# One block, and the expert tiles of graphs 0 to 4 ahead of graph 7

**Profiler page.** The page is one execution under the profiler, slowest core; times in us unless marked ns, Lnnn a source line. Parts: engine busy times, 40 slices in busy tenths (PEclk is TensorE's granted clock), DMA queues, the critical chain, the costliest instruction groups (busy, mean ns, idle before and its releaser), DMA issues. The chain is left out here.

```text
span 790.5 us, 12453 instructions
## 1 busy us (share of the span) xinstructions
PE 660.0 (83%) x3549; PEld 550.9 (70%) x3549; DVE 616.0 (78%) x1426; ACT 388.6 (49%) x676; POOL 385.8 (49%) x380
## 2 busy tenths in 40 slices
PE   3899999999999999999999863898889979997000
PEld 2677788787787887887887652787789868886000
DVE  4578878978879879889787855799899969999211
ACT  2236355374373373473553432776677746775000
POOL 3014132365554663664664734320447761677764
PEclk9999999999999999999999985999999989999555
DMA  9215504124132241241143313244746695575422
GB/s 299 103 54 175 173 27 160 41 82 145 60 127 81 74 153 45 70 175 47 50 147 97 105 43 102 79 141 134 219 146 191 182 261 161 167 208 168 117 73 60
DMA packets 62050, 97.64 MB, mean 124 GB/s; under 512 B 7689, under 2 KB 33951, under 8 KB 61983
## 3 DMA queue, kind: packets, MB, share of 16 engines
q1 hardware_dynamic: 42032, 74.21, 28.6%
q0 software_dynamic: 8192, 16.79, 7.9%
q10 hardware_dynamic: 11758, 5.84, 2.7%
HBM read 63.26 MB, written 33.55 MB: 122 GB/s over the span
## 5 line engine op out<-in xcount | busy, mean ns | idle before, releaser
L202 POOL DMA_INDIRECT sorted_x<-xr,rows_now x128 | 135.5, 1059 | 82.5 <-DVEq L329 46.3
L1226 POOL DMA_INDIRECT got<-sorted_y,y_rows x128 | 127.5, 996 | 72.2 <-issue 39.4
L711 POOL TENSOR_TENSOR zh<-zt,hT 128x512 f32<-128x512 f32 x48 | 63.2, 1316 | 189.6 <-ACT zt L802 189.6
L986 PE MATMUL bank<-A,hN_hi 128*128 128x512 f32 x384 | 154.7, 403 | 0.0
L986 PE MATMUL bank<-A,hN_lo 128*128 128x512 f32 x384 | 151.4, 394 | 0.0
L1435 PE MATMUL bank<-A,g_hi 128*128 x424 | 104.2, 284 | 1.0 <-DVE g_lo L1345 1.0
L1435 PE MATMUL bank<-A,g_lo 128*128 x424 | 103.7, 282 | 0.0
L790 ACT ACTIVATE ag_hi<-bank 128x512 fp32r<-128x512 f32 x48 | 28.6, 596 | 115.0 <-PE bank L986 114.9
L1435 PEld LDWEIGHTS bank<-A,g_hi 128*128 128x128 f32 x424 | 81.1, 191 | 5.4 <-issue 2.9
L986 PEld LDWEIGHTS bank<-A,hN_hi 128*128 128x128 f32 x384 | 72.6, 189 | 17.4 <-DVE hN_lo L876 2.0
L1419 PE MATMUL bank<-xT_hi,w 128*128 128x512 f32 x212 | 83.4, 434 | 0.0
(11 more groups left out here) (179 smaller groups left out, 1449.2 us busy)
## 6 DMA issues: line engine op xcount, KB each, us to landing
stage<-in_adj_dram SPq DMA_DIRECT2D x64, 512.0 KB, 4.0
xg<-sorted_x SPq DMA_DIRECT2D x53, 256.0 KB
sorted_y<-yo SPq DMA_DIRECT2D x53, 256.0 KB, 2.4
sorted_x<-zeros SPq DMA_DIRECT2D x27, 256.0 KB
out_dram<-fo ACTq DMA_DIRECT2D x8, 512.0 KB
sorted_x<-xr,rows_now POOLq DMA_INDIRECT x128
got<-sorted_y,y_rows POOLq DMA_INDIRECT x128
x<-in_x_dram ACTq DMA_DIRECT2D x2, 512.0 KB, 7.7
```

The costliest lines, as they stand in the source:

```text
L202: self.nc.gpsimd.indirect_dma_start(out=self.sorted_x[round_of(b)], out_offset=bass.IndirectOffsetOnAxis(ap=self.rows_now[:, t, k:k + 1].b ...
L711: nc.gpsimd.tensor_tensor(zh[c][:, :], zt[c][:, :], hidden(l, hT)[:, c, :], ALU.mult).then_inc(zh_done, 1)
L986: ins = nc.tensor.matmul(AG[c][:, :], h[:, t, :], A[g][:, t, CH * c:CH * c + CH], start=(t == 0 and h is hidden(l, hN_hi)), stop=(t == T - ...
L1226: nc.gpsimd.indirect_dma_start(out=got[p][:, t, j, :], out_offset=None, in_=sorted_y[r], in_offset=bass.IndirectOffsetOnAxis(ap=y_rows[:, ...
```

**Starting point.**

| What | Value |
|---|---|
| Median of three runs | 791.73 us |
| The profiled execution | 792.26 us, with a span of 790.5 us |
| Mean granted clock of TensorE, as a share of full speed | 0.937 |
| TensorE busy | 660.0 us (83%) |
| VectorE busy | 616.0 us (78%) |
| ScalarE busy | 388.6 us (49%) |
| GpSimd busy | 385.8 us (49%) |
| Busy in 200 to 300 us (graphs) | TensorE 99.10, VectorE 84.42 us |
| Busy in 650 to 700 us (expert tiles) | TensorE 46.92, VectorE 47.22 us |
| Busy in 740 to 791 us (end) | TensorE 0.00, VectorE 8.79, GpSimd 30.43 us |

**Computes.**

```python
def gnn(h, adj, weight, w_ih, w_hh, b_ih, b_hh):        # h = layernorm(x)
    A = (adj != 0).astype(h.dtype)
    for i in range(3):
        m = jnp.einsum('bnd,de->bne', h, weight[i])
        aggr = jnp.einsum('bst,bsd->btd', A, m)
        h = gru_cell(aggr, h, w_ih, w_hh, b_ih, b_hh)
    return h

def ffn(x, Wg, bg, W1, b1, W2, b2):                     # x = layernorm(...)
    _, idx = jax.lax.top_k(x @ Wg + bg, 2)
    mask = jax.nn.one_hot(idx, 8).sum(axis=-2)
    h = gelu(einsum('td,edh->teh', x, W1) + b1)         # 128 -> 256
    y = einsum('teh,ehd->ted', h, W2) + b2              # 256 -> 128
    return einsum('ted,te->td', y, mask)

x = x + gnn(layernorm(x), adj, ...)
x = x + ffn(layernorm(x), ...)
```

**Change tried.** The two blocks become one, so an engine passes on by itself. The groups are graphs 0 to 4, graphs 5 and 6, and graph 7, with 27, 15 and 11 tiles. The order is graphs 0 to 6, the tiles of the first group, graph 7, and the tiles of the other two groups. A tile's rows are loaded four steps ahead into three buffers. Buffers of the expert part lie over those of the graphs, so some waits are for the end of a graph. In graph 7 VectorE does the product of gate and old state that GpSimd does in the others, since GpSimd gathers then. A tile's bias and its final sum are one VectorE operation each on the whole tile, not two each on halves. The sums of gathered rows are made in place, and SyncE stores them. Names that begin with `+` below are after, with `-` before; `...` marks lines left out. `scatter`, `gather`, `graph` and the pad and store helpers do as before.

```diff
-ROUND_GRAPHS = (3, 3, 2)
...
+ROUND_GRAPHS = (5, 2, 1)
...
+        xg = [mem.over(f"xg{i}", [P, CT, P], F32, "A0", 7 * K + i * K // 2) for i in range(2)]
+        xg.append(mem.over("xg2", [P, CT, P], F32, "zt1"))
+        yo = [mem.over(f"yo{i}", [P, CT, P], F32, f"zh{i}") for i in range(2)]
...
+        STRETCH = [(0, FIRST_TILE[1]), (FIRST_TILE[1], M)]
+        LATE = {s: LAST - 1 + s for s in range(2)}
+
+        def steps(s):
+            return range(STRETCH[s][0] - 4, STRETCH[s][1] + 1)
+
+        def there(s, m):
+            return STRETCH[s][0] <= m < STRETCH[s][1]
+
...
+        TABLES_AT = {1: 9, 2: 35}
+        RESULT_ROWS_AT = {0: 3, 1: 11, 2: 37}
+        PADS_AT = {1: {FIRST_TILE[1] - 4: range(E)}, 2: {FIRST_TILE[1] + 9: (0, 1, 2), FIRST_TILE[1] + 10: (3, 4, 5), FIRST_TILE[1] + 11: (6, 7)}}
+        SUMS_AT = {0: ('G', 1), 1: ('G', 2), 2: ('F', 31), 3: ('F', 36), 4: ('F', 46)}
+        CONVERT_AT = (18, 19, 20, 21)
...
+            def pads(r):
+                sp.wait_ge(tab_done, r + 1)
+                sp.sem_inc(passed_by["sp"], 1)
+                sp.wait_ge(scattered, 16 * TOP * T * FIRST_GRAPH[r + 1])
+                sp.sem_inc(passed_by["sp"], 1)
+
+            def pad(r, e):
+                row = nc.values_load(of(tab_pad, E * r + e), engines=[ENGINE.SP], min_val=0, max_val=SPARE)
+                sp.dma_start(sorted_x[r][bass.ds(row, CH), :].rearrange("(p t) d -> p t d", p=P),
+                             zeros[:, :, :].to_broadcast([P, CT, P])).then_inc(padded, 16)
+
+            def step(s, n):
...
+                m = n + 4
+                if there(s, m):
+                    r = round_at(m)
+                    if m == FIRST_TILE[r]:
+                        sp.wait_ge(padded, 16 * (ROUNDS + E * (r + 1)))
+                    if m == STRETCH[s][0]:
+                        sp.wait_ge(ag_full, 6 * (LAST + s))
+                    if m in (STRETCH[s][0] + (2 - STRETCH[s][0]) % 3, ):
+                        sp.wait_ge(h_done, 6 * (LAST + s))
+                    need(sp, xt_full, m - 2)
+                    sp.sem_inc(passed_by["sp"], 1)
+                    row = nc.values_load(of(tab_x, m), engines=[ENGINE.SP], min_val=0, max_val=SPARE)
+                    sp.dma_start(xg[m % 3][:, :, :], sorted_x[r][bass.ds(row, CH), :].rearrange("(p t) d -> p t d", p=P)).then_inc(xg_in[m % 3], 16)
+                m = n - 1
+                if there(s, m):
+                    r = round_at(m)
+                    at = CH * (m - FIRST_TILE[r])
+                    sp.wait_ge(yo_made, m + 1)
+                    sp.dma_start(sorted_y[r][at:at + CH, :].rearrange("(p t) d -> p t d", p=P), yo[m % 2][:, :, :]).then_inc(y_stored[m % 2], 16)
...
+            for n in steps(0):
+                step(0, n)
+                if n == -2:
+                    sp.wait_ge(prep_lo, LAST + 1)
+                    sp.wait_ge(tr_full, turn("in", LAST, 1) + 1)
+                    sp.dma_start(b2_all[:, :, :], b2.rearrange("(o e) d -> o e d", o=1).to_broadcast([P, E, P])).then_inc(b2_in, 16)
+                if n == 0:
+                    sp.wait_ge(w_low, 2)
+                    for t in range(STG):
+                        rows(LAST, t)
+                for i, at in enumerate(CONVERT_AT):
+                    if n == at + 2:
+                        rows(LAST, STG + i)
+
+            for n in steps(1):
+                for r in PADS_AT:
+                    for e in PADS_AT[r].get(n, ()):
+                        if e == 0:
+                            pads(r)
+                        pad(r, e)
+                step(1, n)
+                for q in [k for k, v in SUMS_AT.items() if v[0] == "F" and v[1] == n - 1 or v == ("G", n - FIRST_TILE[1] + 3)]:
+                    store(q)
+            for q in range(B):
+                if q not in SUMS_AT:
...
+            for b in range(LAST):
+                graph(b)
+            scatter(LAST - 2, 0, 4)
+            scale(LAST - 1)
+            scatter(LAST - 2, 4, T)
+            scatter(LAST - 1, 0, T)
+            for q in (0, 1):
+                gather(q, 0, T)
+            gather(2, 0, CT)
+            scale(LAST)
+            gather(2, CT, T)
+            gather(3, 0, T)
+            scatter(LAST, 0, T)
+            for q in range(4, B):
+                gather(q, 0, T)
...
+                            dve.wait_ge(z_done, n + 1)
+                            if l == 0 and c == 0:
+                                dve.wait_ge(prep_t, 4 * b + 4)
+                                for k in range(2):
+                                    dve.wait_ge(y_stored[k], 16 * ((STRETCH[0][1] + 1 - k) // 2))
+                            nc.vector.tensor_tensor(zh[c][:, :], zt[c][:, :], hidden(l, hT)[:, c, :], ALU.mult).then_inc(zh_done, 1)
...
+                    if b == LAST:
+                        totals("G", l)
...
+                m = n - 1
+                if there(s, m):
+                    p = m % 2
+                    y = Y[p].rearrange("p h (t s d) -> p (h t) s d", t=2, s=2)
+                    dve.wait_ge(down, m + 1)
+                    need(dve, y_stored[p], 16 * (m // 2))
+                    nc.vector.tensor_tensor(yo[p][:, :, :], y[:, :, 1, :], b2_all[:, bass.ds(expert[m], 1), :].to_broadcast([P, CT, P]),
+                                            ALU.add).then_inc(y_biased, 1)
+                    dve.wait_ge(y_biased, m + 1)
+                    nc.vector.tensor_tensor(yo[p][:, :, :], y[:, :, 0, :], yo[p][:, :, :], ALU.add).then_inc(yo_made, 1)
...
-                        y = Y[p][h][:, :].rearrange("p (t s d) -> p t s d", t=2, s=2)
-                        nc.vector.tensor_tensor(yb[h][:, :, :], y[:, :, 1, :], b2_all[:, bass.ds(e, 1), :].to_broadcast([P, 2, P]),
-                                                ALU.add).then_inc(y_biased, 1)
...
-                        y = Y[p][h][:, :].rearrange("p (t s d) -> p t s d", t=2, s=2)
-                        nc.vector.tensor_tensor(yo[p][:, 2 * h:2 * h + 2, :], y[:, :, 0, :], yb[h][:, :, :], ALU.add).then_inc(yo_made, 1)
...
+                if s == 0:
+                    for t, at in enumerate(CONVERT_AT):
+                        if n == at:
+                            convert(LAST, t)
+                totals("F", n)
...
+            for b in range(LAST):
+                graph(b)
+            dve.wait_ge(b2_in, 16)
+            for n in steps(0):
+                step(0, n)
+            dve.wait_ge(xt_full, STRETCH[0][1])
+            for t in range(STG, T):
+                convert(LAST, t)
+            graph(LAST)
+            for n in steps(1):
+                step(1, n)
+            for q in range(B):
+                if q not in SUMS_AT:
+                    total(q)
+
...
+                    if b == LAST and c == 0:
+                        pe.wait_ge(yo_made, STRETCH[0][1])
+                        pe.wait_ge(g_made, 2 * STRETCH[0][1])
...
+                    y = Y[k].rearrange("p h (t w) -> p (h t) w", t=2)
+                    for t in range(CT):
+                        rows = slice(P * t, P * t + P)
+                        for c in range(HC):
+                            for gh in (g_hi, g_lo):
+                                ins = nc.tensor.matmul(y[:, t, :], gh[k][c][:, rows],
+                                                       w2_all[:, bass.ds(e, 1), c, :, :].rearrange("p o s d -> p (o s d)"),
+                                                       start=(c == 0 and gh is g_hi), stop=(c == HC - 1 and gh is g_lo))
...
+            for b in range(LAST):
+                graph(b)
+            for n in steps(0):
+                step(0, n)
+            graph(LAST)
+            for n in steps(1):
+                step(1, n)
```

More of the change, by code:

```diff
@@ L21 @@
 STG = 4
-def f32(ap):
-    return ap.bitcast(F32)
[L28 to L32, removed]
 E = 8
@@ new lines, in turn_numbers, with both, routing @@
+def turn_numbers():
+    order = [("in", 0, 0), ("in", 0, 1)]
+    def both(kind, b):
+        order.extend([(kind, b, 0), (kind, b, 1)])
+    def routing(b):
+        both("last", b)
+        both("result", b)
+        order.extend([("scores", b, 0), ("count", b, 0)])
+    for b in range(LAST):
+        if b >= 2:
+            order.append(("count", b - 2, 0))
+        if b >= 1:
+            both("last", b - 1)
+        both("mid0", b)
+        both("mid1", b)
+        if b >= 1:
+            both("result", b - 1)
+        both("in", b + 1)
+        if b >= 1:
+            order.append(("scores", b - 1, 0))
+    order.append(("count", LAST - 2, 0))
+    routing(LAST - 1)
+    both("mid0", LAST)
+    both("mid1", LAST)
+    routing(LAST)
+    return {use: i for i, use in enumerate(order)}
@@ new lines, with turn, __init__, new @@
+TURN = turn_numbers()
+def turn(kind, b, c=0):
+    return TURN[(kind, b, c)]
+class Memory:
+    def __init__(self, nc):
+        self.nc = nc
+        self.top = (nc.sbuf_base + 31) // 32 * 32
+        self.where = {}
+    def new(self, name, shape, dt=F32):
```

(267 more changed lines are left out.)

1551 lines of the change are left out of this document (535 added, 1016 removed).

**Effect.** The edit cost 5.0% of the run time.

The kernel became slower: 832.09 us median (830.04 to 833.23, four runs) against 792.12 us (790.21 to 794.22). The ratio is 1.050, with a 95% interval of 1.0465 to 1.0537. The profiled execution has a span of 831.5 us, 41.0 more than before.

What follows compares the result with a forecast made beforehand. VectorE was taken to pace the expert tiles and GpSimd's gathers to set the end. The sum 791.7 - 27 - 11 + 16 + 4 gave about 773 us, 8 in 10 between 756 and 789.

Steps and rivals of the forecast that it cites:

- the end: Gathers after the last stored tile: 16 remain of about 38, 22 fewer at 1.25 us, about 27 us less.
- VectorE's tiles: Bias and add per tile: two operations for four, 1.65 to 1.36 us, at most 15 us over 53 tiles, perhaps 11 left.
- hand-overs: Between graphs and tiles: two starts of tiles and one of graph 7 instead of one of 30.6 us, together 16 us more.
- the last group's wait: Pads of the last group wait for graph 7's scatter, queued behind gathers: about 4 us added.
- the first start: First start of tiles, with graph 4's last scatters, eight pads and the load: put at 28 us.
- strongest way to slower: Graph 7's scatter holds SyncE's queue 20 us, each hand-over takes 25 us: about 805 us; slower given 0.10.
- The second start: Second start of tiles, among the hand-overs: put at 14 us.
- the step from tiles to graph 7: Start of graph 7, among the hand-overs: put at 5 us.

**Why the prediction was wrong.**

**The main cause.** The new order puts a chain of scatter, pads (zeros that fill up each expert's last tile) and load on the path twice: before the first tiles, which need graph 4's rows while graph 6 ends, and before the last group, which needs graph 7's. With graph 4's rows sent elsewhere, so that only the first of these waits is gone, the kernel took 813.75 us; with the last group reading older rows, so that only the second is gone, 813.15 us; and with both gone 793.51 us, against 832.09 us as changed and 791 to 792 us before. The two are 38.6 us of the 40 us lost.

**The failed step.** The prediction summed 27 us for the end and 11 for VectorE's tiles as gains, and 16 for hand-overs and 4 for the last group's wait as costs, and came to 773 us, 59 less than measured. The prices of the two waits are what failed first: the hand-overs cost 33.5 us for 16, most of it at the first start (44.2 for 28), and the last group's wait 27.4 us in the tiles for 4. These are 41 of the 59. Another 11 are the saving in the tiles, which didn't come; the rest is spread over the other parts. The prediction named this danger, as its strongest way to slower: 20 us of SyncE's queue held up and hand-overs of 25 us, for about 805 us, with 1 in 10 for slower. It is what happened, and was put too small and too unlikely. (Its own terms give 798 us with two such hand-overs and 818 with three, so the 805 doesn't come out of them.)

**The end: right, in part by luck.** The prediction said that a last group of one graph would leave 16 instead of about 38 gathers behind the last tile, 27 us less. Measured, 17 were left, and the span behind the last store fell from 58.5 to 29.9 us, by 28.6. But the stall in the tiles had given GpSimd the time for the gathers of the graphs before. With both waits gone 23 gathers started behind the last store, and the end took 37.6 us, 20.9 less than before.

**The first start of tiles: mis-sized.** The prediction put 28 us between graph 6's last product and the first down product, and named the chain of scatters, eight pads and the load. It was 44.2 us. The chain wasn't added up from prices: the last scatter starts at 423.25 us, the pads follow about 1.3 us apart from 426.71, the last lands at 439.2, the loads and the bias rows come behind them, and VectorE starts at 447.28 us. Only then does the filling of the pipeline begin, 15.2 us here and as much with the first wait taken away. The second start was 17.7 us for 14 forecast, and the step from tiles to graph 7 1.8 for 5.

**The wait of the last group: wrong in size, and only half right in reason.** The prediction gave it 4 us and said that graph 7's scatter would be queued behind gathers. It was: GpSimd made 24 gathers from 664.44 to 696.29 us. But VectorE had the rows ready only 1.91 us after that, so both ended almost together, and by these times earlier rows alone would have returned about 2 us at most (an estimate), and fewer gathers alone nothing. The rows are late because graph 7's whole routing (residual, normalisation, scores, choice, places) runs in steps of the tiles behind it, and the 15 tiles of the group between don't cover it: graph 7's last product ended at 634.75 us, its rows were scattered from 698.20 to about 720 us, and the last group's first tile was loaded at 742.66 us. Taking the wait away made the stretch of tiles behind graph 7 27.4 us shorter. With the pads and their wait merely placed later in SyncE's queue the kernel took 827.83 us, so about 4.3 us are due to loads and stores being held up behind the wait. That a wait holds up what is behind it agrees with the Trainium skill, DMA: Bandwidth & Descriptors, section Anatomy of one DMA — SWDGE (gpsimd) path, by which a semaphore wait happens on the issuing sequencer before dispatch: between 699 and 726 us SyncE issued no load or store of a tile.

**The tile's rate: wrong.** The prediction said that VectorE paces the tiles and that two bias operations of 0.68 us instead of four of 0.41 us save up to 15 us, of which 11 would be seen. The durations came as forecast, 0.69 us each, but the saving is nil: by starts the four took 1.33 us a tile and the two take 1.33 us. Durations overlap, so their sum (4.14 us for a tile's eight operations before) is more than VectorE needs: one behind the other they took 3.46 us (587.01 to 590.47 us). In undisturbed steps the tiles of the kernel before came 3.73 us apart (down products at 587.55, 591.27 and 595.00 us) with no wait on TensorE, so TensorE set the pace there and not VectorE; after, they come 3.75 us apart (757.48, 761.23, 764.98). The 27 tiles of the first stretch took 119.4 us, 4.4 each, the mean of before; what the disturbed steps cost beyond 3.73 us isn't split up here.

That durations overlap agrees with the Trainium skill, Perfetto Trace Analysis, section Per-instruction lifecycle: what the profiler-reported window actually captures, by which VectorE's reported window reaches to the acknowledged write, while the next instruction may prefetch before that: an operation of 0.69 us is followed after 0.61 us by one that doesn't need its result (692.63 and 693.24 us), and after 0.72 us by one that does (691.91 and 692.63 us).

**What the sum lacked beyond its terms.** With the last group's wait taken away 27.4 us came back in the tiles but only 18.9 us in the time, since GpSimd's queue then set the end: graph 7's 16 scatters and 64 gathers behind them, mostly 1.25 us each, ran without a pause from 696.86 to 802.36 us, and VectorE waited 11.19 and 16.77 us for the last two graphs' gathers. The order of before had such a chain at its end already. So even without both waits the order took 793.51 us and was no faster than before. In that kernel's trace, with a span of 797.8 us, the end is 20.9 us shorter than before, but the hand-overs are 14.2 us longer, for a second start of 18.4 us, and the stretches of tiles 10.8 us; what makes the tiles longer stays open.

Not tried: a version in which the scatters of graph 4 and of graph 7 come early enough by themselves, so that what the order could be worth at best stays open.

**What to carry to other kernels.**

Before work is moved ahead of its former place, follow each of its inputs back to the engine that makes it, and add up the chain from the moment it can start, link by link: here rows, scatter, pads, load and first products, against the time that the work in between covers. A group of work made small to shorten the end also gives the group before it less to hide behind. And take an engine's price for a stage from starts, not from summed durations.

**What the runs showed of the hardware.**

A pad whose address comes from a register cost SyncE about 1.3 us from start to start, eight of them 10.43 us; the last of them landed 2.58 us after its issue at the first start of tiles, and 5.29 us at the last group, where other transfers ran. VectorE's operations on 256 columns of PSUM, 0.41 us each by their records, came in pairs of 0.75 us, and four of them took as long (1.33 us) as two on 512 columns. After 24.56 us without work TensorE's four transposes took 1.11 us; later in the tiles, at 465.12 us, they took 0.60 us. The granted clock in the window from 420 to 440 us was 0.50, which is the lower of its two levels, 1.2 GHz. It had fallen before that wait, in graph 6's last products, 128x512 products that take 0.63 us there and 0.40 us at 408.39 us:

```profile
414.00:418.50 4.50, 4.25 (x10) 2.85 (x10) 0.89 (x2) 2.18 (x4) 2.25 (x2) 0.50 0.00 0
...
420.00:440.00 20.00, 0.00 (x0) 0.00 (x0) 4.39 (x10) 0.00 (x0) 3.43 (x4) 0.50 0.40 118
...
550.00:570.00 20.00, 19.69 (x136) 17.82 (x135) 19.65 (x35) 15.41 (x27) 0.00 (x0) 1.00 0.60 194
```

(The columns are the window, its length, busy us and count of TensorE, its weight loads, VectorE, ScalarE and GpSimd, the granted clock, the share of DMA and GB/s.) So the first products behind the wait ran at the lower level, and this start paid in both, in waiting and in a slower clock. That the wait itself lowered the clock isn't shown, since the clock was down before it.
